# A graph layer and an attention layer, moved from two blocks of engine programs into one

### What is the reference?

```python
def layer1(x, adj, weight, bias):                 # graph layer
    return einsum('bnd,do->bno', einsum('nm,bmd->bnd', adj, x), weight) + bias

def layer2(x, adj, Wq, bq, Wk, bk, Wv, bv, Wo, bo):   # attention over the nodes
    q, k, v = (x @ W + b for W, b in ((Wq, bq), (Wk, bk), (Wv, bv)))      # split in 8 heads
    scores = q @ k.T / sqrt(32) + (1.0 - adj) * -1e9
    return softmax(scores) @ v @ Wo + bo

x = layernorm(x + layer1(x, adj, ...))
x = layernorm(x + layer2(x, adj, ...))
```

### What was edited?

The one `Block` is opened by the caller and both functions put their instructions into it. The tail of the first function's VectorE and ScalarE streams is returned as three small functions, and the second function calls them at places of its own. TensorE issues the transposes of batch 0's first two units ahead of the last projection. The queue of SyncE issues the copies of the q parts for heads 0 to 3 first, then the store of batch 7, the copies for heads 4 to 7, and then the load of batch 0's residual into `h`. `ones` is no longer allocated over the first function's buffers.

```diff
+        block = whole.enter_context(nc.Block())          # caller; both functions' own Blocks are gone
 # first function: sync
-            for b in (B - 2, B - 1):
-                sp.wait_ge(x1_ready, b + 1)
-                sp.dma_start(rows(x1_dram, b), h[:]).then_inc(x1_stored, 16)
+            sp.wait_ge(x1_ready, B - 1)
+            sp.dma_start(rows(x1_dram, B - 2), h[:]).then_inc(x1_stored, 16)
 # first function: scalar
-            roots(B - 1)
 # first function: vector
-            second_half(B - 1, 1)
-            normalise(B - 1, 1, B - 1)
+            for w in range(HB // 2, HB):
+                residual(B - 1, 1, w)
 # first function: tensor
-            project(B - 1, 1)
...
+        def last_statistics(dve):
+            dve.wait_ge(h1_ready, HB * B)
+            for t in range(NT // 2, NT):
+                dve.bn_stats(stats[:, t, :], xin[:, 1, t, :]).then_inc(stats_ready, 1)
+            dve.wait_ge(stats_ready, NT * B)
+            dve.sem_inc(passed, 1)
+            for t in range(NT):
+                ins = dve.bn_aggr(moments[:, t, :], stats[:, t, :])
+            ins.then_inc(moments1_ready, 1)
+        def last_roots(act):
+            act.wait_ge(moments1_ready, B)
+            act.activation(std[:], moments[:, :, 1], ACT.Sqrt, bias=eps[:, 0:1]).then_inc(std1_ready, 1)
+        def last_normalise(dve):
+            dve.wait_ge(std1_ready, B)
+            dve.reciprocal(rstd[:], std[:]).then_inc(rstd1_ready, 1)
+            dve.wait_ge(rstd1_ready, B)
+            dve.wait_ge(x1_stored, 16 * (B - 1))
+            for t in range(NT):
+                ins = dve.tensor_scalar(h[:, t, :], xin[:, 1, t, :], moments[:, t, 0:1],
+                                        rstd[:, t:t + 1], ALU.subtract, ALU.mult)
+            ins.then_inc(x1_ready, 1)
 # second function: sync
+            place(0, 0)
+            sp.wait_ge(x1_ready, B)
+            sp.dma_start(rows(x1_dram, B - 1), h[:]).then_inc(x1_stored, 16)
+            place(0, 1)
             sp.wait_ge(x1_stored, 16 * B)
             residual(0)
-            place(0, 0)
-            place(0, 1)
             load_x1(1)
 # second function: scalar, x1_high
+                if b == 0 and f == 0:
+                    act.wait_ge(h1_done, NT // 2 * B)
 # second function: scalar, front (f of 4 copies qk_high)
+                    if after is None and f == 2:
+                        last_roots(act)
                     qk_high(b, f)
 # second function: vector
             for f in range(XF):
                 x1_low(0, f)
+            last_statistics(dve)
             for f in range(4):
                 qk_low(0, f)
+            last_normalise(dve)
             for f in range(VF):
                 values(0, f)
             qk_low(0, 4)
 # second function: tensor
-            for f in range(XF):
+            for f in range(XF - 2):
                 turn_x1(0, f)
+            project_1(pe, B - 1, 1)
+            for f in range(XF - 2, XF):
+                turn_x1(0, f)
+            pe.wait_ge(h1_ready, NT // 2 * B)
             for f in (0, 1):
                 project_qk(0, f)
             rest_of_front(0)
```

More of the change, by code:

```diff
@@ L77, in build, with layer_norm_1 @@
         x1_loaded = sem(whole, "x1_loaded")
-        shared = (psum, ident, mask, w_hi, w_lo, b_rows, b_cols, eps, x1, h, fT_hi, fT_lo,
[L80 to L86, removed]
+        x1_ready = sem(whole, "x1_ready")
+        h1_done = sem(whole, "h1_done")
+        h1_ready = sem(whole, "h1_ready")
+        moments1_ready = sem(whole, "moments1_ready")
+        std1_ready = sem(whole, "std1_ready")
+        rstd1_ready = sem(whole, "rstd1_ready")
+        ones = sb(whole, "ones", [P, HD])
+        shared = (psum, ident, mask, w_hi, w_lo, b_rows, b_cols, eps, x1, h, fT_hi, fT_lo,
+                  mask_ready, x1_stored, x1_loaded, x1_ready, h1_done, h1_ready, moments1_ready, std1_ready, rstd1_ready, ones)
+        block = whole.enter_context(nc.Block())
+        first_layer = layer_norm_1(nc, block, sb, sem, x, adj, weights, biases, x1_dram, shared,
+                                   (B, N, D, NT, DC, HALVES, TPH, GROUPS, SCALE))
+        layer_norm_2(nc, block, sb, sem, x1_dram, out, shared, first_layer,
+                     (B, N, D, NT, DC, HALVES, TPH, HD, HG, GROUPS))
+def layer_norm_1(nc, block, sb, sem, x, adj, weights, biases, x1_dram, shared, sizes):
     B, N, D, NT, DC, HALVES, TPH, GROUPS, SCALE = sizes
     (psum, ident, mask, w_hi, w_lo, b_rows, b_cols, eps, x1, h, fT_hi, fT_lo,
-     mask_ready, x1_stored, x1_loaded) = shared
+     mask_ready, x1_stored, x1_loaded, x1_ready, h1_done, h1_ready, moments1_ready, std1_ready, rstd1_ready, ones) = shared
     CH = HALVES * DC
@@ L135, in layer_norm_1 @@
         yT_lo_ready = sem(ctx, "yT_lo_ready")
-        h_done = sem(ctx, "h_done")
-        h_ready = sem(ctx, "h_ready")
         stats_ready = sem(ctx, "stats_ready")
[L139 to L142, removed]
         passed = sem(ctx, "passed")
@@ L150, in turn_bank @@
             return f if f < NT else DC + (f - NT) % (8 - DC)
-        block = ctx.enter_context(nc.Block())
         @block.sync
@@ L247, in roots @@
             def roots(b):
-                act.wait_ge(moments_ready, b + 1)
-                act.activation(std[:], moments[:, :, 1], ACT.Sqrt, bias=eps[:, 0:1]).then_inc(std_ready, 1)
+                act.wait_ge(moments1_ready, b + 1)
+                act.activation(std[:], moments[:, :, 1], ACT.Sqrt, bias=eps[:, 0:1]).then_inc(std1_ready, 1)
             for f in range(NT // 2):
@@ L302, in residual @@
                 h2 = xin[:, u, 2 * w:2 * w + 2, :]
-                dve.wait_ge(h_done, HB * b + w + 1)
+                dve.wait_ge(h1_done, HB * b + w + 1)
                 dve.tensor_tensor(h2, psum[:, CH + w, :].rearrange("p (t d) -> p t d", t=2), h2, ALU.add) \
-                   .then_inc(h_ready, 1)
+                   .then_inc(h1_ready, 1)
             def statistics(b, u, w):
-                dve.wait_ge(h_ready, HB * b + w + 1)
+                dve.wait_ge(h1_ready, HB * b + w + 1)
                 for t in (2 * w, 2 * w + 1):
@@ L316, in moments_of @@
                     ins = dve.bn_aggr(moments[:, t, :], stats[:, t, :])
-                ins.then_inc(moments_ready, 1)
+                ins.then_inc(moments1_ready, 1)
             def normalise(b, u, stores):
-                dve.wait_ge(std_ready, b + 1)
-                dve.reciprocal(rstd[:], std[:]).then_inc(rstd_ready, 1)
-                dve.wait_ge(rstd_ready, b + 1)
+                dve.wait_ge(std1_ready, b + 1)
+                dve.reciprocal(rstd[:], std[:]).then_inc(rstd1_ready, 1)
+                dve.wait_ge(rstd1_ready, b + 1)
                 if stores is not None:
@@ L383, in _, with project @@
                 batch(2 * j + 1, 1, 2 * j)
-            second_half(B - 1, 1)
-            normalise(B - 1, 1, B - 1)
+            for w in range(HB // 2, HB):
+                residual(B - 1, 1, w)
+        def project(pe, b, half):
+            pe.wait_ge(yT_lo_ready, CH * b + DC * (half + 1))
+            for w in range(half * HB // 2, (half + 1) * HB // 2):
+                for t in range(2):
+                    cols = slice((2 * w + t) * P, (2 * w + t + 1) * P)
+                    for dc in range(DC):
+                        terms = split_terms(fT_hi[:, dc, cols], fT_lo[:, dc, cols], w0_hi[:, dc], w0_lo[:, dc])
+                        for n, (lhsT, rhs) in enumerate(terms):
+                            ins = pe.matmul(psum[:, CH + w, t * D:(t + 1) * D], lhsT, rhs,
+                                            start=(dc == 0 and n == 0), stop=(dc == DC - 1 and n == 2))
+                ins.then_inc(h1_done, 1)
         @block.tensor
@@ L413, in chunk @@
                     ins.then_inc(yT_done, 1)
[L415 to L426, removed]
             pe.wait_ge(ident_ready, 1)
@@ L439, in _ @@
             pe.wait_ge(w0_lo_ready, 1)
-            project(0, 0)
+            project(pe, 0, 0)
             chunk(0, 0, 3)
@@ L445, in batch @@
                 chunk(b, u, 0)
-                project(b - 1, 1)
+                project(pe, b - 1, 1)
                 chunk(b, u, 1)
                 chunk(b, u, 2)
-                project(b, 0)
+                project(pe, b, 0)
                 chunk(b, u, 3)
@@ L455, in _, with layer_norm_2 @@
                 batch(2 * j + 1, 1)
-            project(B - 1, 1)
-def layer_norm_2(nc, sb, sem, x1_dram, out, shared, sizes):
+        def last_statistics(dve):
[6 more added lines that the diff above has]
+                ins = dve.bn_aggr(moments[:, t, :], stats[:, t, :])
+            ins.then_inc(moments1_ready, 1)
+        def last_roots(act):
+            act.wait_ge(moments1_ready, B)
+            act.activation(std[:], moments[:, :, 1], ACT.Sqrt, bias=eps[:, 0:1]).then_inc(std1_ready, 1)
+        def last_normalise(dve):
+            dve.wait_ge(std1_ready, B)
+            dve.reciprocal(rstd[:], std[:]).then_inc(rstd1_ready, 1)
+            dve.wait_ge(rstd1_ready, B)
```

(7 more changed lines are left out.)

### Where does the old version spend its time?

One profiled execution on the slowest core, in us unless ns is written; L12 is line 12 of the kernel. 1 busy time (PEld: TensorE's weight loads), 2 busy tenths in 40 slices (PEclk: granted clock), 3 DMA queues, 4 the chain that ended last, 5 costly groups with the idle time before them and its releaser, 6 DMA issues.

```text
span 1533.5 us, 39894 instructions
## 1 busy us (share of the span) xinstructions
PE 1466.3 (96%) x15936; PEld 1234.6 (81%) x15936; DVE 1164.4 (76%) x2420; ACT 1094.1 (71%) x2002; POOL 307.4 (20%) x453
## 2 busy tenths in 40 slices
PE   7999997999999999999999989998999999999995
PEld 6888886788878887888788878887888788887884
DVE  5544345788778887888688868886888688878885
ACT  4221211799779976998599859985998689868985
POOL 5232420110022112211221022113201311132101
PEclk9999999999999999999999999999999999999998
DMA  6112223700081007200730063004500360026000
GB/s 209 56 55 86 79 82 102 173 2 2 2 206 44 2 3 185 65 2 2 164 85 2 2 144 106 2 2 116 134 2 2 78 172 2 2 58 164 1 3 28
DMA packets 64672, 100.65 MB, mean 66 GB/s; under 512 B 7536, under 2 KB 50160, under 8 KB 64496
## 3 DMA queue, kind: packets, MB, share of 16 engines
q1 hardware_dynamic: 59888, 85.61, 20.7%
q0 software_dynamic: 4608, 12.59, 3.9%
HBM read 31.07 MB, written 16.78 MB: 31 GB/s over the span
## 4 chain that ended last, share of the span: by engine, by line
PE 70%; SPq 5%; DMA 3%; DVE 3%; ACT 2%; issue 1%; POOL 0%; DVEq 0%
PE psum L1065 29%; PE psum L1040 18%; PE psum L1086 17%; SPq L623 5%; DMA q_parts<-probsT 3%; PE psum L1009 2%; PE psum L1000 2%; PE psum L977 1%; PE psum L1072 1%; DVE probsT L840 1%; DVE psum L874 1%; DVE stats L852 1%; DVE probsT L887 1%; ACT probs L796 0%; ACT probsT L748 0%
## 5 line engine op out<-in xcount | busy, mean ns | idle before, releaser
L874 DVE CUSTOM_DVE_ANT_0 psum<-psum,mask 128x1024 f32<-128x1024 f32 x512 | 628.9, 1228 | 141.8 <-issue 114.1
L796 ACT ACTIVATE probs<-psum,far 128x1024 f32<-128x1024 f32 x512 | 572.2, 1118 | 64.0 <-DVE far L874 54.3
L1065 PE MATMUL psum<-ident,probs 128*128 128x128 f32 x4096 | 544.8, 276 | 0.5
L1065 PEld LDWEIGHTS psum<-ident,probs 128*128 128x128 f32 x4096 | 483.9, 143 | 71.9 <-issue 25.0
L1040 PE MATMUL psum<-k_parts,q_parts 96*128 96x512 f32 x1024 | 374.3, 447 | 28.9 <-DMA q_parts<-probsT 23.1
L782 ACT ACTIVATE probsT<-psum 128x512 f32<-128x512 f32 x512 | 304.6, 595 | 53.7 <-PE psum L1065 51.1
L1086 PE MATMUL psum<-probsT,v 128*32 128x128 f32 x8192 | 276.7, 276 | 3.1 <-ACT probsT L789 3.1
L887 DVE COPY probsT<-psum 128x512 f32<-128x512 f32 x384 | 260.1, 677 | 3.3 <-PE psum L1065 3.3
L1086 PEld LDWEIGHTS psum<-probsT,v 128*32 128x32 f32 x8192 | 208.2, 109 | 45.8 <-issue 44.5
L1040 PEld LDWEIGHTS psum<-k_parts,q_parts 96*128 96x128 f32 x1024 | 157.4, 193 | 87.4 <-issue 55.4
L703 POOL TENSOR_TENSOR recip_wide<-recip,ones 128x128 f32<-128x128 f32 x128 | 51.1, 399 | 678.7 <-DVE recip L892 678.6
(11 more groups left out here) (90 smaller groups left out, 1601.0 us busy)
## 6 DMA issues: line engine op xcount, KB each, us to landing
q_parts<-probsT SPq DMA_DIRECT2D x96, 128.0 KB, 4.4
k_parts<-probsT POOLq DMA_DIRECT2D x96, 128.0 KB, 5.8
q_parts<-q_staged SPq DMA_DIRECT2D x96, 128.0 KB, 2.8
k_parts<-x SPq DMA_DIRECT2D x96, 128.0 KB, 2.7
xin<-in_x SPq DMA_DIRECT2D x8, 1024.0 KB, 6.4
x_rows<-h SPq DMA_DIRECT2D x8, 1024.0 KB, 8.4
x<-x_rows SPq DMA_DIRECT2D x8, 1024.0 KB, 7.4
h<-x_rows SPq DMA_DIRECT2D x8, 1024.0 KB, 5.9
```

What stands on the lines that cost most here:

```text
L796: act.activation(probs[:, i % 2], slot(i), ACT.Exp, bias=far[:, i:i + 1], scale=-1.0, accum_out=sums[:, i // HG, i % HG:i % HG + 1]).then_ ...
L874: dve.tensor_tensor_reduce(slot(i), slot(i), mask[:, i // HG % NT, :], 1.0, FAR, ALU.add, ALU.min, far[:, i:i + 1]).then_inc(masked, 1)
L1065: ins = pe.transpose(psum[:, ring_bank(kind, i), t * P:(t + 1) * P], probs[:, i % 2, kt * P:(kt + 1) * P], ident[:])
```

### How fast was the old version?

| | |
|---|---|
| time, median of 3 runs | 1533.12 us (1531.53 to 1534.48) |
| the profiled execution: its own time, its span | 1535.31 us, 1533.5 us |
| TensorE, matmul, busy | 1466.3 us (96%) |
| VectorE busy | 1164.4 us (76%) |
| ScalarE busy | 1094.1 us (71%) |
| GpSimd busy | 307.4 us (20%) |
| DMA moved | 100.65 MB, mean 66 GB/s |

### Did it help?

The kernel needs nearly the same time, 0.48% less.

The changed kernel takes 1527.38 us (median of 6 runs, 1526.41 to 1528.61) beside 1535.03 us for the kernel before on the same chips (6 runs). The ratio is 0.9952, with a 95% interval of 0.9941 to 0.9964. Taken off 1533.12 us that is 7.4 us, between 5.5 and 9.0. The profiled execution of the changed kernel took 1527.12 us, and its span is 1525.3 us where that of before was 1533.5 us.

What follows compares the result with a forecast made beforehand. The prediction took one chain from batch 0's transposes to the third score, then a full TensorE, as the bound: 1533.1 - 8.1 + 0.5, about 1525.5 us. It predicted 1525.3 us, range 1522.0 to 1529.0.

Steps and rivals of the forecast that it cites:

- the first `fT_hi` copy would come 8.1 us earlier: Batch 0's front: first fT_hi copy waits only for the last projection's end, moving the chain from 254.80 to 246.73, 8.1 us.
- the shift would last to the end: From batch 0's third score on, TensorE is full, so a shift of the chain should last to the end.
- VectorE has room for batch 7's statistics and normalisation between its copies: VectorE takes statistics, about 2 us, between fT_lo and q/k copies, and normalisation, 2.67 us, ahead of the values: no loss.
- A few tenths for a slow start: Projections may lose a slow start, as TensorE no longer leaves a long wait: some tenths of a us, not summed.
- the late load of `h` would give back 0.5 us: Load of h lands near 298, GpSimd wants it at 297.2; may slip a microsecond, giving back about 0.5 us.
- The feared stall of over 10 us: Load of h over 10 us late, GpSimd's add delays its widening, attention stalls, near 1537 us; chance of slower 0.03.

### Why was the prediction right, and where it missed?

The main cause, as measured: the gain comes from the place of batch 7's statistics, root and normalisation in VectorE's and ScalarE's order of work. Before, batch 0's front stood behind them in every engine. Two kernels that differ in this order alone (both with one block, the new SyncE queue and all transposes behind the last projection) took 1534.37 us with the old order and 1526.98 us with the new one.

A trace shows the parts up to the third score, the third product of `k_parts` and `q_parts` for batch 0 on TensorE. Going from the kernel before to the changed one in steps, the time from the last residual addition to the third score falls from 32.1 to 30.3 us with the two blocks merged and every order kept, to 29.9 us with the SyncE queue reordered, to 24.4 us with VectorE's and ScalarE's work reordered, and to 23.7 us with half the transposes moved ahead of the last projection. Of 8.4 us, 5.5 us are the reordering on VectorE and ScalarE, 1.8 us the meeting of the engines, 0.7 us the early transposes and 0.4 us the queue. Each of these times is from one trace, and the 0.4 us is too small to be called shown; of the steps, the timed runs resolve only the reordering on VectorE and ScalarE, and the merged blocks with every order kept gave 0.9988 of the time before (0.9974 to 1.0003). The shares belong to that sequence of steps: with the engines in the new order, the queue in the old order cost 16.2 us. What VectorE and ScalarE carry each wasn't separated; batch 7's normalisation alone, put ahead of the q and k copies on VectorE, cost 3.7 us.

Of the 5.5 us, 1.4 us are the projections' speed. With the old order TensorE waited 5.84 us in front of them, the granted clock was 0.75 and 0.91 of full speed in the two slices of 5 us from 250 to 260 us, and from the first projection to the first q copy it took 7.3 us. With the new order the clock was 1.00 in both and it took 5.9 us.

**That the first `fT_hi` copy would come 8.1 us earlier: right.** It came 8.1 us after the last residual addition's start before, and starts with it now, at the same 247.66 us. The prediction took this shift from the gap between two rows of before, and did not divide it: the merged blocks alone, with every order kept, moved that copy by 4.9 us and the third score by 1.8 us only, since the next engine, VectorE, was still busy with the normalisation.

**That the shift would last to the end: right.** From the third score to the end the span took 1254.7 us before and 1253.9 us after, a difference within the 2.5 us by which this stretch varied over the eight kernels traced.

**That VectorE has room for batch 7's statistics and normalisation between its copies: right, because of where they were put.** The third low copy, which releases the q parts, ran at 254.86 us after waiting 0.62 us for ScalarE, so VectorE was on schedule. With the normalisation put ahead of these copies instead, the third score came 3.7 us later.

**A few tenths for a slow start, left out of the sum: there.** The q copies moved by 8.7 us (16.7 to 8.0), 0.6 more than the first copy; from there to the third score 0.3 us were lost again (15.4 to 15.7). Before, the granted clock was 0.61 and 0.70 of full speed in the two slices of 5 us from 250 to 260 us, behind the long wait, and sixteen transposes took 3.65 us; in the changed kernel it was 1.00 in both, and eight took 1.04 us. The Trainium skill (TensorE: Matmul & The Clock Gate, Part 1: The HAM clock gate) names two levels for that clock, half (1.2 GHz) after idleness and full (2.4 GHz) when busy; the traces agree, with 0.50 from 280 to 285 us, behind a wait of 16.7 us, in the changed kernel with its queue order put back.

**That the late load of `h` would give back 0.5 us: this step missed.** It put the load where the load of `x` had stood (297.10), 8.1 us earlier and 4 us later by the store's traffic. The SyncE queue before, then changed:

```profile
278.66 1.86 SPq L623 DMA_DIRECT2D q_parts<-q_staged  x3
...
292.02 3.25 SPq L623 DMA_DIRECT2D k_parts<-x  x3
```

```profile
271.09 0.58 SPq L697 DMA_DIRECT2D x_rows<-h  x1
271.72 3.72 SPq L648 DMA_DIRECT2D q_parts<-q_staged  x3
...
288.85 1.86 SPq L648 DMA_DIRECT2D k_parts<-x  x3
```

The 4 us were near. From the end of the last issue for heads 0 to 3 to the end of the last one for heads 4 to 7 it is 16.65 us before and 19.66 us after: 3.0 us for the store, 0.6 of them its own issue and the rest longer issues of the copies behind it. What was wrong is the place. The load of `x` is issued only when the copies for heads 4 to 7 have landed, and stood 1.8 us behind the last of them (295.27 to 297.10); the load of `h` waits only for the store, and was issued directly behind the last copy, at 290.75. With the q copies 0.4 us earlier than by 8.1 us as well, it was issued 3.2 us earlier behind the last residual addition than forecast (43.1 us instead of 46.3). It came 0.23 us late for GpSimd, whose next widening still waited 0.18 us for VectorE, so TensorE lost nothing by it. The feared stall of over 10 us did not come.

In sum 7.4 us (5.5 to 9.0) were measured. The prediction's sum gave 7.6 us and its last line 7.8, from a median of 1533.1 us. Both sizes that were off, the 0.5 us given back and the slow start left out, made the forecast gain too small, and the trace shows 8.4 us in front of the third score. The interval of the timed runs holds all of these, so that the forecast lies so near their median is in part luck.

### What carries over to other kernels?

A wait at a block's end is not the price of the block's end: look at what the engine that comes last is doing there, and whether the next stage needs that result. Here removing the meeting alone was worth 1.8 us of a 7 us wait; most of the rest needed the tail's work to be moved behind the copies that the next stage waits for. And once a producer is moved late, whatever waits for it in an in-order queue has to move as well: leaving the store ahead of the q copies turned a gain of 7 us into a loss of 7 us.

### What did the runs show of the hardware that was not expected?

A store and a load of 1 MB each, from issue to landing, took 4.8 and 5.3 us in the kernel before, where nothing else of size was moving. In the changed kernel, with the copies for heads 4 to 7 behind the store and ahead of the load on the same queue, they took 5.3 and 6.4 us. With the queue order put back they took 7.5 and 11.9 us, the store beside the twelve k copies of 128 KB that GpSimd had issued, the load beside the twelve q copies. The Trainium skill (DMA: Bandwidth & Descriptors, Issuing engines are not separate DMA queues) says that DMAs of all issuing engines run on the same 16 DMA engines and interleave; the trace agrees: the 7.5 us were against copies that GpSimd had issued.

An issue of a 128 KB copy can hold the SyncE queue for much longer than 0.6 us. In the chain of waits of the changed kernel (start, us, what) an issue takes 0.6 us at first and 2 us and more soon after:

```profile
255.64 0.61 SPq L648
...
260.34 2.36 SPq L648
...
262.75 2.05 SPq L648
```

GpSimd issued its twelve k copies from 257.63 to 263.92 us, beside these. The DMA engines were busy 95% of the slice from 260 to 265 us, but busy engines alone don't explain the long issues: from 278 to 284 us an issue took 0.6 us again (1.86 us for three) with the engines busy 93% and 91% of the slices from 275 to 285 us. With the queue order put back, where GpSimd had issued its copies before, the twelve q copies took 9.8 us. So the long issues stand where other transfers ran beside SyncE's copies, as GpSimd's k copies here or the store in the changed kernel (3.72 us for the three behind it); why isn't shown. The stretch of twelve q copies is as long in the changed kernel (15.4 us) as before (15.2 us), and is the longest piece of the chain in front of the third score. What would shorten it wasn't tried.
